# Front and end of an eight-core transformer layer: first x tiles taken piece by piece, Wv quarters and casts issued later, last rows in halves

### Which function is being tuned?

```python
def attn(x):                                  # x: layernormed input
    q, k, v = (x @ W for W in (Wq, Wk, Wv))   # split into 16 heads of 128
    scores = einsum('bthd,bshd->bhts', q, k) * tril(ones)   # masked to 0, not to -inf
    a = softmax(scores / T ** 0.5)
    return einsum('bhts,bshd->bthd', a, v).reshape(B, T, D) @ Wo

def ffn(x):
    g = (x @ gate_w.T) * gate_s
    u = (x @ up_w.T) * up_s
    return (silu(g) * u) @ down_w.T * down_s

x = x + layernorm(attn(layernorm(x)))
x = x + layernorm(ffn(layernorm(x)))
```

### What was edited?

The first four tiles' products with the first quarter of Wv are made in pieces of four of the sixteen contractions, in an order that follows the arrival of tiles and pieces; eight tiles instead of six form the prologue. The x tiles go round four buffers for the first 24 tiles (12 on even cores), which hold up the space of the later Wv quarters; the second quarter is issued after five rstd's, the third only after tile 24 is normalized. ACT makes a small activation ahead of the first tile. On odd cores each cast of stage 2 waits for the exponential of its step, and two of a head's four casts stand some steps later. In the last block the remaining down weights are loaded ahead of the y tiles, one y addition waits until POOL has the last tile's rstd, and the last tile is scaled, added and stored in two halves.

```diff
--- before.py
+++ after.py
@@ -24,7 +24,9 @@
 DORD = (0, 4, 1, 5, 2, 6, 3)
 DFORM = (4, 5, 2, 6)
 UNITS = range(1, 12)
-NPRO = 6
+NPRO = 8
+FIRST = (("t", 0), ("t", 1), (0, 0), (1, 0), (0, 1), (1, 1), ("t", 2), (2, 0), (2, 1), (0, 2), (1, 2), (2, 2),
+         ("t", 3), (3, 0), (3, 1), (3, 2), (0, 3), (1, 3), ("t", 4), (2, 3), (3, 3), ("t", 5))
 NVP = NX // 2
 VORD = (0, 6, 5, 3, 4, 1, 2)
 VLAST = (6, 0, 5, 3, 4, 1, 2)
@@ -46,6 +48,7 @@
         self.blocks = ([(18, 4), (22, 4), (26, 4), (30, 2)] if odd
                        else [(0, 4), (4, 4), (8, 4), (12, 4), (16, 2)])
         self.nb = len(self.blocks)
+        self.nx4 = 24 if odd else 12
         self.ffn = [6, 8] if odd else [6, 6, 6]
         self.foff = [sum(self.ffn[:b]) for b in range(len(self.ffn))]
 
@@ -199,7 +202,7 @@
         first = npc - 4 * len(UNITS) - 6 * free
         for h in range(H - 1):
             if h in UNITS:
-                at += [h * self.nh + s for s in (8, 24, 36, 40)]
+                at += [h * self.nh + s for s in (8, 24, 39, 44)]
             else:
                 m = first if h == 0 else 6
                 at += [h * self.nh + (self.nh - 5) * k // m for k in range(m)]
@@ -383,11 +386,14 @@
     pass
 
 
-def x_tile(c, S, u):
-
-    if u in (2, 3):
-        return c.xe[u - 2], S[f"xe{u - 2}"], 16
-    return c.xs[u % 2], S[f"xin{u % 2}"], 16 * (u // 2 if u >= 4 else 1)
+def x_tile(c, K, S, u):
+
+    if u < K.nx4:
+        k, v = u % 4, u // 4 + 1
+        if k >= 2:
+            return c.xe[k - 2], S[f"xe{k - 2}"], 16 * v
+        return c.xs[k], S[f"xin{k}"], 16 * v
+    return c.xs[u % 2], S[f"xin{u % 2}"], 16 * (K.nx4 // 4 + (u - K.nx4) // 2 + 1)
 
 
 def alloc(nc, c, plans):
@@ -489,6 +495,7 @@
     c.cb = small("cb", 18, F32)
     c.mh = small("mh", 1, F32)
     c.l32 = small("l32", 1, F32)
+    c.warm = small("warm", 1, F32)
     c.st = small("st", 48, F32)
     c.st4 = small("st4", 8 * 24, F32)
     c.mv = small("mv", 2 * NMV, F32)
@@ -506,7 +513,7 @@
         "kqf kq sfull edone pvd zs sel zbd lnd rzr vsd vse nd "
         "ofull ofree yadd zrd t3d t3f gq ga gd sc zf zl dfull dr dm da ff fh dwd fn fa plp "
         "xin0 xin1 wv00 wv01 wv02 wv03 wv1 wv2 wv3 vst0 vst1 vst2 vst3 "
-        "vt vx vq vs vd wv3b wr0 wr1 wr2 vin0 vin1 as0 as1 as2 as3 pve cw cg cl cd0 cd1 ul0 ul1 um us0 us1 gsl dsl xe0 xe1 "
+        "wm vt vx vq vs vd wv3b wr0 wr1 wr2 vin0 vin1 as0 as1 as2 as3 pve cw cg cl cd0 cd1 ul0 ul1 um us0 us1 gsl dsl xe0 xe1 "
         "wod0 wod1 wod2 wod3 ai0 ai1 ai2 xi0 xi1 xi2 ys0 ys1 ys2 zs0 zs1 "
         "ra0 ra1 rb0 rb1 ss0 ss1 gl0 gl1 gl2 gl3 gl4 gl5 gl6 gl7 gl8 gl9 gl10 gl11 gl12 "
         "dl0 dl1 dl2 dl3 dl4 dl5 fw0 fw1 lf ly so yl0 yl1 yl2 yl3 yl4 yl5 yl6 yl7 fs").split()
@@ -648,9 +655,21 @@
 
 
     E.wait_ge(S["cst"], 7)
-    transposes(0)
-    transposes(1)
-    for u, q in K.pro[0]:
+    def vpiece(u, k):
+        E.wait_ge(S["tfree"], u + 1)
+        for i in range(4 * k, 4 * k + 4):
+            wv_ready(0, i)
+            t = E.matmul(c.ps[:, (2 + u) * 512:(3 + u) * 512], xT[:, i, u * 128:(u + 1) * 128],
+                         wv[0][:, i * 512:(i + 1) * 512], start=i == 0, stop=i == 15)
+        if k == 3:
+            t.then_inc(S["vfull"], 1)
+
+    for u, k in FIRST:
+        if u == "t":
+            transposes(k)
+        else:
+            vpiece(u, k)
+    for u, q in K.pro[0][4:]:
         vjob(u, q)
         if u + 2 <= NPRO:
             transposes(u + 2)
@@ -976,7 +995,7 @@
     E.memset(c.vsuf[:], 0.0).then_inc(S["dcst"], 1)
 
     def xstats(u):
-        x, sem, v = x_tile(c, S, u)
+        x, sem, v = x_tile(c, K, S, u)
         E.wait_ge(sem, v)
         stats(quarters(x), c.st[:, 24 * (u % 2):24 * (u % 2) + 24])
 
@@ -1417,6 +1436,8 @@
                 scale(q, "C21", 1, t, 0)
                 if q == 1:
                     whole(1, t)
+                    if b == last and t == nt - 1:
+                        E.wait_ge(S["rst"], nln)
                     if b == last and t > 0:
                         y_add(nt + t - 1)
 
@@ -1492,11 +1513,18 @@
         E.wait_ge(S[f"yl{t}"], 16)
         E.tensor_tensor(f, f, c.ylast[odd][t][:], op=ALU.add).then_inc(S["fa"], 1)
 
+    def y_add_last(t):
+        for k in range(2):
+            f = c.fl[odd][:, t * 2048 + k * 1024:t * 2048 + (k + 1) * 1024]
+            E.wait_ge(S["fn"], 2 * K.foff[last] + t + 1 + k)
+            E.wait_ge(S[f"yl{t}"], 16)
+            E.tensor_tensor(f, f, c.ylast[odd][t][:, k * 1024:(k + 1) * 1024], op=ALU.add).then_inc(S["fa"], 1)
+
     for b, tb in enumerate(K.ffn):
         for n in range(NP):
             pair(b, n)
         down(b, tb)
-    y_add(K.ffn[last] - 1)
+    y_add_last(K.ffn[last] - 1)
 
 
 def act_program(E, K, c, S):
@@ -1514,7 +1542,7 @@
         E.wait_ge(S["rst"], u + 1)
         if u >= 2:
             E.wait_ge(S["tfull"], u - 1)
-        E.activation(c.xn[u % 2][:], x_tile(c, S, u)[0][:], AF.Identity, scale=c.rs[:, m:m + 1],
+        E.activation(c.xn[u % 2][:], x_tile(c, K, S, u)[0][:], AF.Identity, scale=c.rs[:, m:m + 1],
                      bias=c.nm[:, m:m + 1]).then_inc(S["nrm"], 1)
 
     pend = []
@@ -1541,12 +1569,14 @@
         pend.append((n, u, q))
 
 
-    for u in range(3):
+    E.wait_ge(S["cst"], 8 + K.no)
+    E.activation(c.warm[:], c.l32[:], AF.Identity).then_inc(S["wm"], 1)
+    for u in range(5):
         lnorm(u)
     for u, q in K.pro[0]:
         vevac(u, q)
-        if u + 3 <= NPRO + 1:
-            lnorm(u + 3)
+        if u + 5 <= NPRO + 1:
+            lnorm(u + 5)
     for u, q in K.pro[1]:
         vevac(u, q)
     for u in range(NPRO, NX):
@@ -1769,7 +1799,10 @@
         f = c.fl[odd][:, t * 2048:(t + 1) * 2048]
         m = nln % NMV
         E.wait_ge(S["rst"], nln + 1)
-        E.activation(f, f, AF.Identity, scale=c.rs[:, m:m + 1], bias=c.nm[:, m:m + 1]).then_inc(S["fn"], 1)
+        w = 1024 if t == K.ffn[last] - 1 else 2048
+        for k in range(0, 2048, w):
+            E.activation(f[:, k:k + w], f[:, k:k + w], AF.Identity, scale=c.rs[:, m:m + 1],
+                         bias=c.nm[:, m:m + 1]).then_inc(S["fn"], 1)
         nln += 1
 
 
@@ -1813,20 +1846,14 @@
     for t, u in enumerate(K.own):
         E.memset(c.cb[:, t:t + 1], (NX - 1 - u) * 128.0 * 2.0 ** -32).then_inc(S["cst"], 1)
     E.memset(c.l32[:], -LN232).then_inc(S["cst"], 1)
-    wv_load(1, c.wv[1], S["wv1"])
-    for u in range(6):
-        rstd()
-    if not odd:
-        E.wait_ge(S["nrm"], 4)
-        wv_load(2, c.wv[2], S["wv2"])
-    rstd()
-    rstd()
-    if not odd:
-        wv_load(3, c.wv3[0], S["wv3"])
-    for u in range(8, NX):
-        if odd and u == 16:
-            E.wait_ge(S["nrm"], 4)
+    for u in range(NX):
+        if u == 5:
+            wv_load(1, c.wv[1], S["wv1"])
+        if u == K.nx4 + 2:
+            E.wait_ge(S["nrm"], K.nx4)
             wv_load(2, c.wv[2], S["wv2"])
+        if u == K.nx4 + 3 and not odd:
+            wv_load(3, c.wv3[0], S["wv3"])
         rstd()
     if odd:
         E.wait_ge(S["nrm"], NX - 1)
@@ -1879,6 +1906,8 @@
             E.wait_ge(S["kqf"], m)
             w_load(n)
         if g in K.cast_at:
+            if odd:
+                E.wait_ge(S["edone"], g + 1)
             cast(K.cast_at[g])
 
 
@@ -1904,11 +1933,11 @@
 
 
     for u in range(NX):
-        if u in (4, 5):
+        if 4 <= u < K.nx4 + 2:
             E.wait_ge(S["nrm"], u - 3)
-        elif u >= 6:
+        elif u >= K.nx4 + 2:
             E.wait_ge(S["nrm"], u - 1)
-        to, sem, v = x_tile(c, S, u)
+        to, sem, v = x_tile(c, K, S, u)
         E.dma_start(to[:], x[u * 128:(u + 1) * 128, :]).then_inc(sem, 16)
 
 
@@ -2156,16 +2185,16 @@
                 for t in range(2):
                     y_load(t)
             for j in range(6):
-                if n == 12 and b == last and j == 1:
-                    E.wait_ge(S["ff"], 8 * (2 * b + 1) + 8)
                 dw_free(b, n, j)
                 dw_load(b, n + 1, j)
                 if j == 2 and b < last and n < K.ffn[b + 1]:
                     z_load(b + 1, n)
                 if j == 2 and b < last and 0 <= n - 8 < K.nearly:
                     g_load(b + 1, n - 8)
-                if n == 12 and b == last and 1 <= j and j + 1 < tb:
-                    y_load(j + 1)
+            if n == 12 and b == last:
+                E.wait_ge(S["ff"], 8 * (2 * b + 1) + 8)
+                for t in range(2, tb):
+                    y_load(t)
         if b < last:
             for i, j in enumerate(K.after):
                 if not odd or i > 0:
@@ -2178,13 +2207,13 @@
             E.wait_ge(S["dm"], K.dscaled(b, 1, "C21", tb // 2 - 1))
             for m in range(len(K.gslots[b + 1]) - K.nds, len(K.gslots[b + 1])):
                 g_load(b + 1, m)
-        elif tb == 8:
-            y_load(7)
     for t in range(K.ffn[last]):
         r = K.foff[last] + t
-        E.wait_ge(S["fa"], 2 * K.foff[last] + t + 1)
```

(7 more changed lines are left out.)

### What does the profiler show before the change?

One profiled execution on the slowest core, in us unless ns is written; L12 is line 12 of the kernel. 1 busy time (PEld: TensorE's weight loads), 2 busy tenths in 40 slices (PEclk: granted clock), 3 DMA queues, 4 the chain that ended last, 5 costly groups with the idle time before them and its releaser, 6 DMA issues.

```text
span 3451.7 us, 53638 instructions; the slowest of 8 cores (3362.5 to 3451.7 us)
## 1 busy us (share of the span) xinstructions
PE 3359.1 (97%) x17564; PEld 1669.2 (48%) x17564; DVE 2148.8 (62%) x2849; ACT 1306.8 (38%) x1702; POOL 352.1 (10%) x674
## 2 busy tenths in 40 slices
PE   6999999999999999999989999999999999999997
PEld 3454445555545555555534456666444444444443
DVE  3554427888878888877785766666446444443536
ACT  3441017777766777777762221111001222111001
POOL 1110001111111111111111211111000000000002
PEclk9999999999999999999999999999999999999998
DMA  7662148677776656576865569765787676554557
GB/s 188 189 175 59 43 92 104 139 130 139 134 128 137 137 136 141 133 142 104 103 160 196 186 220 279 250 225 214 236 270 225 226 226 201 153 153 150 152 152 273
DMA packets 223508, 578.25 MB, mean 168 GB/s; under 512 B 109760, under 2 KB 109760, under 8 KB 194752
## 3 DMA queue, kind: packets, MB, share of 16 engines
q1 hardware_dynamic: 130528, 402.74, 37.4%
q0 software_dynamic: 21984, 148.91, 24.0%
q10 hardware_dynamic: 70720, 23.08, 2.7%
HBM read 544.26 MB, written 210.76 MB: 219 GB/s over the span
## 4 chain that ended last, share of the span: by engine, by line
PE 91%; DMA 4%; DVE 2%; issue 1%; ACT 1%; POOL 0%; SPq 0%; DVEq 0%; ACTq 0%; POOLq 0%
PE ps L869 26%; PE ps L699 18%; PE ps L922 12%; PE ps L739 8%; PE ps L719 8%; PE ps L598 6%; PE ps L814 6%; PE ps L642 5%; DMA xs<-x 1%; DMA vh<-vscr 1%; DVE acc L1091 1%; PE ps L607 1%; DMA dw<-sdw 1%; DVE st L961 0%; DMA gw<-sgu 0%
## 5 line engine op out<-in xcount | busy, mean ns | idle before, releaser
L1606 ACT ACTIVATE P<-ps 128x1024 bf16<-128x1024 f32 (+2 forms) x752 | 738.9, 985 | 361.7 <-PE ps L719 285.3
L1091 DVE TENSOR_TENSOR acc<-acc,P 128x1024 f32<-128x1024 f32 (+4 forms) x752 | 744.2, 990 | 82.3 <-ACT P L1606 11.8
L699 PE MATMUL ps<-xT_o,wr_o 128*128 128x512 bf16 (+1 forms) x3072 | 750.1, 371 | 2.1
L869 PE MATMUL ps<-z,gw 128*128 128x512 bf16 x2464 | 532.1, 379 | 1.7 <-DMA gw<-sgu 1.7
L699 PEld LDWEIGHTS ps<-xT_o,wr_o 128*128 128x128 bf16 x3072 | 297.9, 98 | 311.5 <-issue 11.5
L739 PE MATMUL ps<-P,vh 128*128 128x512 bf16 (+1 forms) x1760 | 432.8, 340 | 9.2 <-POOL P L1861 8.7
L719 PE MATMUL ps<-qh_o,kh 128*128 128x512 bf16 (+1 forms) x1760 | 432.9, 340 | 5.1 <-ACT P L1606 4.5
L869 PEld LDWEIGHTS ps<-z,gw 128*128 128x128 bf16 x2464 | 241.0, 98 | 292.7 <-issue 2.2
L922 PE MATMUL ps<-dw,F 128*128 128x512 bf16 x1232 | 267.2, 379 | 0.5 <-DMA dw<-sdw 0.5
L739 PEld LDWEIGHTS ps<-P,vh 128*128 128x128 bf16 x1760 | 170.3, 98 | 175.3 <-issue 15.8
L1861 POOL TENSOR_SCALAR_AFFINE_SELECT P<-P 128x128 bf16<-128x128 bf16 x224 | 148.0, 685 | 1047.7 <-ACT P L1606 1047.5
(11 more groups left out here) (156 smaller groups left out, 2979.5 us busy)
## 6 DMA issues: line engine op xcount, KB each, us to landing
guc<-gu POOLq DMA_DIRECT2D x44, 1024.0 KB, 12.1
gr<-guc SPq DMA_DIRECT2D x44, 1024.0 KB, 7.9
gw<-sgu SPq DMA_DIRECT2D x88, 512.0 KB, 4.4
dw<-sdw SPq DMA_DIRECT2D x80, 512.0 KB, 5.0
sgu<-gs POOLq DMA_DIRECT2D x66, 512.0 KB, 5.6
gw<-guc SPq DMA_DIRECT2D x66, 512.0 KB, 5.0
xs<-x SPq DMA_DIRECT2D x30, 1024.0 KB, 5.8
dw<-dwc SPq DMA_DIRECT2D x60, 512.0 KB, 4.7
```

Of the source, the lines that this page charges most:

```text
L699: t = E.matmul(c.ps[:, b:b + w], c.wr[odd][n % 3][:, i * 128:(i + 1) * 128], xT[:, i, src:src + w], start=i == 0, stop=i == 15)
L869: t = E.matmul(c.ps[:, bk:bk + w].rearrange("p (t c) -> p t c", c=128), wt[:, gu * 1024 + k * 128:gu * 1024 + (k + 1) * 128], zf[:, k], st ...
L1091: E.tensor_tensor(c.acc[:, dst:dst + w], c.acc[:, dst:dst + w], P[:, src:src + w], op=ALU.add).then_inc(S["zs"], 1)
L1606: E.activation(c.P[g % 6][:, 0:nc], c.ps[:, b:b + nc], AF.Exp, scale=1.0 / 64.0).then_inc(S["edone"], 1)
```

### What were the times without the change?

| | |
|---|---|
| median time of 3 runs | 3451.6 us (3450.45 to 3501.71) |
| the profiled execution | 3453.21 us, span 3451.7 us on core 3 |
| spans of the odd cores | 3447.4, 3451.7, 3449.8, 3449.2 us |
| spans of the even cores | 3362.5, 3370.8, 3368.7, 3366.9 us |
| PE busy on core 3 | 3359.1 us (97%) |
| DVE, ACT, POOL busy | 2148.8, 1306.8, 352.1 us |
| PE's share of the chain that ended last | 91% |
| second quarter of Wv (2048 KB as written), issued at 7.44 us | landed 39.8 us later |

### What was predicted before the run?

The odd cores set the time, bound by PE, busy 97% of the span. Gains of 6 (front), 3 (attention), 4 and 3 us (end) sum to 16 us, from 3451.6 to about 3436 us, range 3420 to 3453 us.

### Did it help?

The edit hardly moved the run time (-0.43%).

The changed kernel took 3437.6 us against 3452.3 us before (medians of two and of four executions), a ratio of 0.9957 with an interval of 0.9941 to 0.9974. The predicted 3436 us was 1.6 us off. The stated range of 3420 to 3453 us also holds the time of the kernel before, so it is the single figure, and not the range, that the result tests. (All numbers here are from executions in which neither die ran slow.) In the profiled executions the four odd cores ran 3447.4, 3451.7, 3449.8 and 3449.2 us before and 3434.1, 3432.9, 3431.0 and 3436.0 us after: a mean of 3449.5 and of 3433.5 us. The even cores, at 3364.0 to 3371.7 us after, still do not set the end.

What follows compares the result with a forecast made beforehand.

Steps and rivals of the forecast that it cites:

- feed-forward: Gate, up and down products of both blocks: the forecast's sum held no term for them, so no gain.
- attention step: Attention stage: spreading the casts may remove or only shift the 6.8 us wait for a head's V; counted 3 us.
- front step: First tiles: work by pieces and Wv's second quarter moved out of the way fill idle PE time; counted 6 us.
- ceiling: Most the front could give: 10.6 us of PE idle and reduced-clock time, plus about 5 us for slow busy time.
- end step: End of the last block: down weights ahead of y win 4 us, shorter POOL operation and halves 3 us.
- shorter tail behind PE: After the last matmuls: POOL's 2.15 us operation shrinks and halves cut the last scaling, addition and store; 3 us.

### Why was the prediction right in its sum and wrong in most of its steps?

**The total was right because its errors cancelled.** The forecast of 16 us, from 3451.6 to 3436 us, met a measured 3437.6 us. It was made of 6 us at the front, 3 us in attention, 7 us at the end and nothing in the feed-forward. The traces give 1.1, 7.1, 2.5 and about 5 us (means of the four odd cores in one profiled execution each, with 0.3 us in the output projection). That 3437.6 us came so near 3436 us is luck.

**The main cause is a stall of PE on a head's V load, which the edits to the casts took away.** Before, POOL issued two weight casts together 0.6 us ahead of the V load; it then landed after 26.2 us instead of the usual 6.4, PE stood for 6.8 us and afterwards ran at 0.50 of its clock, which cost about 3 us more, and the attention stage took 1320.8 to 1322.2 us on three of four odd cores. After, it took 1311.8 to 1312.6 us on all four. In the profiles of the four kernels without the edits to the casts, the twelve V loads with the first cast of a pair just ahead of them landed after 16.4 to 26.2 us, and the other 212 issued later than 490 us within 11.3 us. With the two cast edits undone in the changed kernel the stage went back to 1317 to 1319.3 us on three cores and the time to 3446.6 and 3447.0 us; with the cast edits alone on the kernel before, no core stalled and the ratio was 0.9988 (0.9977 to 0.9999). That ratio is smaller than the stage gain. Part of this is that the profile of before was an unlucky one: with the front edits alone, the end edits alone, and everything but the cast edits, the stage took 1316.5, 1315.2 and 1316.9 us on average, 3 to 5 us above the 1312.2 us after, where the kernel before had 7.1 us. The time is that of the slowest of four such cores.

How much of the whole gain is the casts' is less sure than that they are its largest part. Undoing them in the changed kernel cost 9.2 us (timed apart; 8 us by an estimate on one chip), but adding them alone to the kernel before won only 3.4 us of median time. The parts tried alone do not add up to the whole: the front gave +3.9 us, the casts -3.4 and the end -3.0 (one execution), all against the 3447.3 us of the kernel before on that chip. Against the kernel before as timed with the experiments on two chips (3447.3 and 3448.9 us) the 3437.6 us are 10 to 11 us less and not 15. What makes up the difference was not tried.

**The attention step was mis-sized.** The prediction named the 6.8 us wait for V as possibly going, but counted 3 us, since it might only shift. It counted 6.8 us at most and left out the slow clock behind it: a hit core lost 8 to 10 us, and the average over odd cores was 7.1. (Against the three other profiles without the cast edits the average gain is 3 to 5 us, so the 3 us were nearer than this pair of profiles shows, but by no reasoning that the prediction gave.) Moving the casts to steps 39 and 44 does most of this: in one profile it alone left no wait for V, because a mask operation then stands between the two casts and they are issued 14.4 us apart. The wait for the exponential alone put them only 6.2 us apart, the first still just ahead of the load, and one core of four still stalled (landing 25.0 us). With both, the V loads of these heads landed within 8.5 us.

**The front step failed.** For the first tiles the prediction expected the move of Wv's second quarter out of the way and the work by pieces to win 6 us; it also said that the DMA engines were full and the quarter soon wanted, which is what ruled. (Its ceiling was a little high as well: 5.1 us busy at 0.78 and 6.3 at 0.54 of the clock give 4.0 us to win, not about 5.) The waits for Wv (8.6 us on core 3) went, and the clock at 30 to 40 us rose from 0.54 to 0.85, but the quarter was now issued at 36.8 us and shared full engines (share 0.95 to 1.05 from 30 to 60 us) with the loads of x tiles 7 to 9: that of tile 8, issued at 38.9 us, took 18.2 us, and PE stood 4.4 us ahead of tile 8. The gain to the half-size products was 1.1 us, and the front alone on the kernel before gave a ratio of 1.0009 (0.9997 to 1.0021). With the load of the second quarter left out of the changed kernel, the first stage was 5.2 us shorter still, so with PE's work in the same order it was the loads that held it. The Trainium skill, Trainium Kernel Development and Optimization, § Key Constraints, says that loads from the different queues run on the same 16 DMA engines and interleave; the trace agrees: tile 8 took 18.2 us beside the load of Wv's quarter, which POOL issues, and 6.8 us without it.

**The end step was half right.** The prediction counted 4 us for down weights ahead of y and 3 us for the shorter tail behind PE. Down weights ahead of y shortened PE's last part by 5.8 us (26.9 to 21.1). But the part behind PE grew from 21.3 to 24.6 us, which the prediction did not see: it had no term for the work on earlier tiles that DVE still has in hand. Before, DVE waited for PE's results there, 1.0 to 1.7 us on each odd core; after, on none, and it is behind. On core 3 PE's last matmul ended at 3430.98 us before and DVE took up the last tile at 3432.34, 1.4 us later; after, 3408.45 and 3414.69, 6.2 us later. DVE was meanwhile at work on earlier tiles and on y additions of 2.29 us each, as its timeline shows (before, then after):

```profile
3430.13 2.29 DVE L1493 TENSOR_TENSOR fl_o<-fl_o,yl 128x2048 f32<-128x2048 f32 x1 [0.66 <-ACT fl_o L1772]
3432.34 0.68 DVE L1416 TENSOR_TENSOR fl_o<-ps,fl_o 128x512 f32<-128x512 f32 x1
...
3434.91 2.29 DVE L1493 TENSOR_TENSOR fl_o<-fl_o,yl 128x2048 f32<-128x2048 f32 x1
```
```profile
3407.72 2.29 DVE L1514 TENSOR_TENSOR fl_o<-fl_o,yl 128x2048 f32<-128x2048 f32 x1 [1.63 <-ACT fl_o L1804]
3409.93 0.68 DVE L1435 TENSOR_TENSOR fl_o<-ps,fl_o 128x512 f32<-128x512 f32 x1
...
3412.50 2.28 DVE L1514 TENSOR_TENSOR fl_o<-fl_o,yl 128x2048 f32<-128x2048 f32 x1
3414.69 0.68 DVE L1435 TENSOR_TENSOR fl_o<-ps,fl_o 128x512 f32<-128x512 f32 x1
```

The halves and the freed POOL operation did their part: from the last statistics to the end of the last addition it was 8.1 us before (3434.98 to 3443.09) and 6.3 us after (3417.33 to 3423.67). But the store behind it took 8.6 us before and 9.2 us after, so halving it gave nothing that shows. Of the 5.8 us that PE won, 2.5 us reached the end; with the end edits alone on the kernel before it was 2.9 of 6.8 us.

**The feed-forward was left out, and gained about 5 us.** The prediction put it at nothing. Of the 5 us, 3.1 us lie in gate and up of the second block, where PE's wait for gate weights (1.7 us on core 3, 2.6 us on core 7) is gone on all odd cores, and 1.8 us in the first block. No part of the change touches these stages. Gate and up of the second block took 532.6 us with the front edits alone on the kernel before, 533.4 with the cast edits alone, 533.9 with the end edits alone, 534.9 with the later steps of the two casts alone, 533.5 with everything but the cast edits, and 531.6 on all four cores only with all together. The wait for gate weights was there on 19 of 20 odd cores in the profiles without the front edits, on 5 of 8 with these but not both cast edits, and on 1 of 8 with both. So it goes with the front and the casts, but why is not settled; that the loads there meet those of other cores at another moment was not tried. The 1.8 us of the first block are no more than profiles of other kernels with this block unchanged differ by (609.8 to 611.7 us, against 611.9 before and 610.1 after).

### What carries over to other kernels?

A transfer that is not on the critical path still costs when it is issued just ahead of a load that is (here up to 6.8 us of wait, and nothing when it was issued 0.1 us behind): look for a load whose slowest landing is far above its median, and see what was queued in the microsecond before it. A stall of PE is worth its length plus the matmuls that follow at half clock (6.8 and about 3 us here), and on several cores the time pays for the worst one. Where a stall comes by chance, one profile of before is one draw: look at several before a stage's gain is put down to the change. Where a wait in front of PE is taken away near the end, ask which engine is next: here DVE gave back more than half.

### What did the runs show of the hardware that was not expected?

A 1 MB load from the Sync queue that lands in a median of 6.4 us took 26.2 us when two float32-to-bf16 casts of 1 MB each (as written) were issued on POOL's queue 0.6 us ahead of it, 25.0 us when one was issued 0.6 us ahead and a second 5.6 us behind it, 15.0 us when one was issued 0.7 us ahead and the second 13.7 us behind it, and 8.3 us when both were issued behind it, the first by 0.1 us. POOL's small operation on a 128x1 tile took 0.22 us by itself and 2.12 to 2.14 us beside a DVE addition of two SBUF operands of 128x2048.
